# A fused attention and feed-forward kernel: first-layer weights loaded in two bursts, one residual load queued later, other PSUM banks at the end of one stage

**Profile.** How to read it: one execution, slowest core, us unless ns; L and a number is a source line. 1 busy time by engine, 2 the same in 40 slices (tenths; PEclk the granted TensorE clock), 3 DMA queues, 4 the chain that set the end, 5 groups by cost and what they waited for, 6 DMA issues and landing times.

```text
span 1114.6 us, 13926 instructions; the slowest of 8 cores (1110.5 to 1114.6 us)
## 1 busy us (share of the span) xinstructions
PE 1070.7 (96%) x5120; PEld 486.9 (44%) x5120; DVE 344.9 (31%) x709; ACT 313.3 (28%) x512; POOL 96.9 (9%) x171
## 2 busy tenths in 40 slices
PE   5899999999999999999999589999999999999996
PEld 2454444444444444444444234444444444444443
DVE  0663732333443333333342022214003300330033
ACT  0563432222333222332231203302330133013300
POOL 7320000000000000000000112001000000000000
PEclk9999999999999999999999889999999999999999
DMA  9999983443333444444349989943401230121012
GB/s 124 165 181 209 165 183 64 104 104 89 73 88 83 104 86 104 105 104 102 87 61 161 159 157 150 188 116 113 77 1 38 77 75 1 38 79 36 1 40 74
DMA packets 154834, 110.54 MB, mean 99 GB/s; under 512 B 119696, under 2 KB 129936, under 8 KB 154768
## 3 DMA queue, kind: packets, MB, share of 16 engines
q0 software_dynamic: 31120, 62.94, 28.3%
q1 hardware_dynamic: 123648, 46.72, 21.6%
HBM read 88.69 MB, written 25.17 MB: 102 GB/s over the span
## 4 chain that ended last, share of the span: by engine, by line
PE 77%; DMA 14%; DVE 3%; SPq 2%; issue 2%; POOL 1%; ACT 0%; another core or an unknown queue 0%; DVEq 0%; POOLq 0%; ACTq 0%
PE pAll L115 77%; DMA xn<-xr 4%; DMA x2s<-xf 3%; SPq L111 2%; DMA pT<-pb 2%; DMA wkb<-wk 2%; DMA uT<-ub 2%; DVE st L266 1%; DVE st L268 1%; POOL wkb L109 1%; POOL wqb L109 0%; DMA xnT<-xn 0%; DVE xn L283 0%; DVE pb L538 0%; DVE nmx L507 0%
## 5 line engine op out<-in xcount | busy, mean ns | idle before, releaser
L115 PE MATMUL pAll<-xn,pT 128*128 128x512 bf16 x1024 | 225.8, 382 | 11.0 <-DMA pT<-pb 11.0
L115 PE MATMUL pAll<-xnT,qt 128*128 128x512 bf16 x1024 | 225.4, 379 | 1.1 <-ACT bm L439 0.8
L115 PE MATMUL pAll<-x2T,w1b 128*128 128x512 bf16 x1024 | 222.6, 379 | 0.0
L115 PEld LDWEIGHTS pAll<-xn,pT 128*128 128x128 bf16 x1024 | 100.6, 98 | 134.0 <-issue 14.9
L115 PEld LDWEIGHTS pAll<-xnT,qt 128*128 128x128 bf16 x1024 | 100.0, 98 | 122.4 <-issue 2.0
L115 PEld LDWEIGHTS pAll<-x2T,w1b 128*128 128x128 bf16 x1024 | 99.8, 98 | 120.0 <-issue 1.1
L507 DVE TENSOR_REDUCE nmx<-pAll 128x1 f32<-128x1024 f32 x64 | 78.0, 1222 | 183.0 <-PE pAll L115 183.0
L513 ACT ACTIVATE pb<-pAll,nmx 128x1024 bf16<-128x1024 f32 x64 | 71.3, 1113 | 170.5 <-DVE nmx L507 170.5
L115 PE MATMUL pAll<-w2b,h1b 128*128 128x512 bf16 x512 | 113.1, 379 | 0.0
L115 PE MATMUL pAll<-w2b,h1a 128*128 128x512 bf16 x512 | 113.1, 379 | 0.0
L115 PEld LDWEIGHTS pAll<-w2b,h1b 128*128 128x128 bf16 x512 | 50.1, 98 | 60.4
(11 more groups left out here) (86 smaller groups left out, 587.3 us busy)
## 6 DMA issues: line engine op xcount, KB each, us to landing
xf<-xo POOLq DMA_DIRECT2D x16, 512.0 KB, 4.3
x2s<-xf POOLq DMA_DIRECT2D x16, 512.0 KB, 2.9
w1b<-w POOLq DMA_DIRECT2D x8, 1024.0 KB, 24.9
w2b<-w POOLq DMA_DIRECT2D x8, 1024.0 KB, 32.0
x2r<-x2s POOLq DMA_DIRECT2D x16, 512.0 KB, 4.5
y<-yt SPq DMA_DIRECT2D x15, 512.0 KB, 2.6
xn<-xo POOLq DMA_DIRECT2D x16, 256.0 KB, 30.5
xn<-xr POOLq DMA_DIRECT2D x16, 256.0 KB, 57.8
```

Of the source, the lines that this page charges most:

```text
L115: e.matmul(o, l, m, start=f, stop=s), after, sig)
```

**Timings so far.**

| what | before |
|---|---|
| median of 3 runs | 1120.28 us (1120.1 to 1120.97) |
| the profiled execution, its own time | 1116.19 us |
| its span, slowest core | 1114.6 us (all cores 1110.5 to 1114.6) |
| PE busy | 1070.7 us, 96% of the span |
| mean granted PE clock of that core | 0.990 |
| granted PE clock, 605 to 615, 615 to 625, 635 to 645 us | 1.00, 0.83, 0.53 |
| DMA in the six 10 us windows from 605 to 665 us | 195, 133, 172, 177, 161, 166 GB/s |
| PE's first work on the scores, idle before it | 1.1 us in all, 0.8 of it ended by ScalarE's copy `bm` (L439) |
| w1b, 8 transfers of 1024 KB: issue to landing | 12.3 to 38.4 us, median 24.9 |
| w1b issues: first, next three, last four | 574.19, 590.21, 615.56 us |

**Computes.**

```python
x = x + layernorm(attn(layernorm(x), W_qkv, W_out))
x = x + layernorm(ffn(layernorm(x), router_w, w1, b1, w2, b2))
# attn: B, S, H = 8, 2048, 1024 (the sequence is viewed as 4 x 4096 x 1024 outside)
#   scores = q k^T / sqrt(1024); softmax; ctx = attn v; out = ctx W_out^T
# ffn: F = 4096; gelu(x w1 + b1) w2 + b2, times the sum of the two renormalised router weights
```

**Change tried.** A bank counter is set back to 2 before the sixteen parts of B. Loads 0 to 3 of w1 no longer wait for the transposed probabilities of tile 14 (`t_pT[e - 1]`, with e = 15), only for the scores that read their buffer; loads 4 to 7 wait for the transposed probabilities of tile 15 where they waited for the transposed context of tile 13. The residual load of tile 15 stands behind `finish_b` of tile 13 in the program.

```diff
         if g == 1:
             load_q(0)
             load_q(1)
+    rot[0] = 2
     for n in range(16):
...
     softmax_tail(e)
     rescale(e)
-    load_w1(0, None)
-    for n in range(1, 4):
-        load_w1(n, t_pT[e - 1])
+    for n in range(4):
+        load_w1(n, None)
     context(e - 2)
     copy_u(e - 2)
     transpose_u(e - 2)
     transpose_p(e)
     for n in range(4, 8):
-        load_w1(n, t_uT[e - 2])
+        load_w1(n, t_pT[e])
     out_proj(e - 3)
     finish_a(e - 3)
     finish_b(e - 3)
-    load_x(e)
     context(e - 1)
     copy_u(e - 1)
     transpose_u(e - 1)
     out_proj(e - 2)
     finish_a(e - 2)
     finish_b(e - 2)
+    load_x(e)
     for fc in range(6):
         ffn1(0, fc)()
```

**Outcome.** Faster: a run takes 0.87% less time than it did.

| what | before | after |
|---|---|---|
| median, runs of the same comparison | 1120.19 us (4 runs) | 1109.39 us (4 runs, 1109.26 to 1111.48) |
| ratio | | 0.9913, 95% interval 0.9891 to 0.9936 |
| the profiled execution, its own time | 1116.19 us | 1109.26 us |
| its span, slowest core (core 0 both times) | 1114.6 us | 1107.7 us |
| from the first matmul of context 13 to the first of the second feed-forward product | 134.78 us | 123.33 us |

The kernel became faster by 0.9%. Times and ratios here leave out executions in which one die ran at a lower clock. The ratio is not that of the two medians, which is 0.9904; the profiled execution of the kernel before was 4.0 us faster than its median, so the spans differ by less than the medians. The last two rows are differences of start times in the timelines of TensorE (PE), both on core 0.

The account below looks back on a forecast made before the run. PE was taken to bound the kernel, with tail waits of 2.16, 10.61 and 4.72 us. Gains together up to about 18 us, less added transfer delays, left 15 us: 1105 us, 1100 to 1114 us in 8 cases of 10.

Parts of the forecast that it names:

- the sum: Tail and end of B: gains together up to about 18 us, less added delays, leaving 15 us, so 1105 us.
- this step: On POOL before out_proj 14: xf load waited for store x2s behind w1, holding the power operation; queued later, it does not.
- the 4.72 us of the old kernel's wait: PE's wait for xf of tile 13 before out_proj 14, claimed to come from POOL and to go.
- The wait of 10.61 us at the context product of tile 15 (context 15) and the clock behind it go.: Before context 15: most of the 10.61 us wait for pT and the 2.2 us of clock are removed.
- the reason given: Before context 15: w1 loads 4 to 7, held until pT of tile 15 lands, end contention; landing near 627 us.
- a transfer of up to 24 us is free; I estimate 21: Before context 14: pT of tile 14, beside w1 loads 1 to 3, estimated at 21 us, costs nothing up to 24.
- the far case: pT of tile 14 takes 40 us, context 14 starts 16 us late: 1124 us; chance of slower 0.09.
- The second half: In the 1124 us case, POOL waits for tile 15's transfer before w1's last loads, delaying the stores and w2.
- save under 1 us: At the end of B, the other banks save under 1 us.
- may come 2 to 4 us late: Behind pT of tile 14: the transfer of uT, 17.81 us before, may come 2 to 4 us late.
- the 2.16 us wait of before: PE's wait for uT of tile 13 before out_proj 13, 2.16 us in the kernel before.

**Why the prediction was right or wrong.**

The direction and the range held: 1105 us was forecast with 1100 to 1114, and the kernel took 1109.39. It said a gain of 15 us; the ratio gives 9.7 us (0.87% of 1120.19). Two terms of the sum were too favourable, and a third was too cautious. That the errors partly made up for each other is luck: on core 0 they were 9.1 us (12.1 us of waiting and slow work at the context product of tile 14, where the sum added 3) and 5.8 us (the banks) one way and 5.5 us (a wait and clock that the sum left out) the other.

**The main cause of the measured outcome** is that the residual load of tile 15 no longer stands in GpSimd's order ahead of the power operation that the output projection of tile 14 (out_proj 14) depends on. With that load alone put back the kernel took 1119.04 us, 0.21% slower than the kernel before (interval 0.09 to 0.33%): the rest of the change, without it, gains nothing. Moved alone in the old kernel, it gained 0.45% (0.30 to 0.59%), about half of the 0.87%. The other half is time that the new order of the w1 loads frees in the tail, less what it and the banks cost; without the move that time is lost again in a longer wait, 8.42 us against 4.72, at out_proj 14. The prediction had this step right: the load waited for a store behind w1, and the power stood behind the load. With the load put back the power ran at 662.01 us, in the changed kernel at 634.99. The sum gave it only the 4.72 us of the old kernel's wait; beside the new order of the w1 loads it was worth 1.1%.

**Right: the wait of 10.61 us at the context product of tile 15 (context 15) and the clock behind it go.** Tile 15's transposing transfer took 6.7 us instead of 40.6, landing near 626 us where 627 was forecast, and context 15 ran without a wait in 13.98 us. But the reason given, that holding loads 4 to 7 back frees it, was not needed here. With those four loads put back alone the kernel took 1108.58 us, as good as the changed one: the early burst was over, the transfer had moved nearly all its packets before those of loads 4 to 7 came, and TensorE (PE) came to context 15 only at 642 us, late by its wait at context 14. The gap matters where loads 1 to 3 keep their old place: with only those three put back, neither context waited and the kernel took 1101.72 us, while with the residual load moved alone, without the gap, context 15 waited 13.32 us.

**Wrong in size: the step "a transfer of up to 24 us is free; I estimate 21", for tile 14's transposing transfer beside four loads of w1.** It took 33.65 us, and context 14 waited 9.20 us and ran 2.86 us long: 12.1 us that the sum did not have. The prediction gives no working for the 21. Beside w1 the transfer moved packet for packet with it (930 against 928 in 6 us) and so got one byte in five, and as its 4128 packets of 254 bytes face 4160 of 1,007 bytes, it ended when the burst ended. The prediction had a nearer figure at hand, the 40.6 us of tile 15's transfer, and used it only as the far case. Of that case the first half came: context 14 started 13.5 us later than before, 4.3 us of them from earlier stages. The second half, late stores and w2, did not: behind context 14 PE waited for nothing in the tail.

**Wrong in sign: the other banks "save under 1 us".** They saved 0.82 us at the end of B, the product of wv and wo, and cost 2.97 and 0.90 us at its start, with 2.8 us of slower work behind it (31.31 us from B's first matmul to the scores, where 128 matmuls take 27.6 and 0.90 was waiting; the granted clock was 0.50 from 116 to 120 us). On core 0, which had it worst, the stretch from the projections to the scores grew by 5.8 us and the first context came 5.0 us later; over the eight cores the stretch grew by 3.2 us on average. Alone, the banks made the old kernel 0.27% slower (0.12 to 0.43%), about 3 us. The forecast counted the bank that the scores take at the end of B and not the banks that B takes at its start: those of the last two projected pieces, whose copies ScalarE had not done.

**Too cautious: the transfer of uT behind it "may come 2 to 4 us late".** uT, the transposed context of tile 13, landed at 620.7 us where it had landed at 615.0, 5.7 us later, but that cost nothing: since context 14 waited, out_proj 13 came at 629.25 us and lost the 2.16 us wait of before and its 1.6 us of clock as well. The 1.7 us of clock behind the wait at out_proj 14 went too; the sum had counted the clock at context 15 alone.

The sum as it ran on the slowest core: 23.0 us of waits and slow work in the tail became 12.1, and the first context came 5.0 us later for the banks. What the moved load and the w1 bursts are worth apart depends on each other, so the 0.87% is not split further. Not run was the changed kernel with both the banks and loads 1 to 3 put back; whether the two gains add up stays open.

**What to carry to other kernels.**

Here two queues moved packet for packet, so a transfer of many small packets beside a burst of as many large ones ended with the burst. Ask which transfer has a deadline and start the burst behind it; moving a burst earlier only moves the wait if another transfer with a deadline stands there. An engine that works in program order and mixes transfers with small computations held a computation of 0.6 us behind a transfer's wait of 29 us, and moving the transfer was worth more once other waits had been removed (1.1% against 0.45%). When a buffer rotation is shifted, check both ends: the last users that the next stage waits for, and the first buffers it takes, whose copies may stand behind other work.

**What the runs showed of the hardware.**

Not expected: how closely the two queues are paired, whatever the packets' size: 890 packets of w1 against 892 of the transposing transfer, 928 against 930 and 912 against 911 in three stretches of 6 us of the changed kernel. The same 1 MB transposing transfer took 6.7, 13.2, 14.7, 22.3, 33.65 and 40.6 us in these runs, by what ran beside it.

A wait of 9.2 us also cost clock. Windows of the changed kernel around it (span, length, busy time and count of PE, PEld, DVE, ACT, POOL, granted PE clock, DMA share, GB/s):

```profile
606.00:612.00 6.00, 0.00 (x0) 0.00 (x0) 2.96 (x6) 2.12 (x4) 0.00 (x0) 0.68 1.09 172
612.00:616.00 4.00, 3.43 (x9) 1.23 (x10) 0.00 (x0) 0.76 (x1) 0.00 (x0) 0.50 0.68 57
616.00:620.00 4.00, 3.95 (x14) 1.54 (x14) 0.00 (x0) 0.00 (x0) 0.00 (x0) 0.70 1.24 274
620.00:630.00 10.00, 10.00 (x47) 4.58 (x47) 0.00 (x0) 0.44 (x1) 3.65 (x5) 1.00 0.62 108
```

PE stood idle from 603.4 to 612.57 us. The granted clock averaged 0.68 in the idle window from 606 us, so it fell while PE was idle; it was 0.50, the lower of the two levels (1.2 of 2.4 GHz), in the window from 612 us, and back at 1.00 in that from 620 us. The 2.86 us are what the first matmuls at the lower level cost.
